# A fused attention and mixture-of-experts layer: weight loads on another queue, the first norm's root by Newton steps, the shared feed-forward placed anew

## The edit

- The seven weight pieces are loaded through ACT's DMA queue at places of their own in the timetable (WEIGHT_LOADS), no longer through SP's queue at its iterations 12 to 15; their conversions (WEIGHTS) stand later, by 3 to 8 units (6 to 7 for most of the first pieces).
- The root of the first norm isn't an ACT Sqrt any more: DVE makes a first guess from the bits (ln_guess), and GpSimd makes three Newton steps of four operations on 128 x 4 values (ln_apply). The pieces that finish batch 2 (FINISH_THIRD) stand earlier.
- The two float16 parts of a chunk's hidden rows are made by ACT and DVE (shared_parts), no longer by GpSimd.
- The list after the loop begins at k = -3 with a chunk, the index product (idx) and the first gathers follow there, the last three chunks stand at k = 9 to 11 (before: 33 to 37), the down products at k = 4 to 28 (before: 3 to 17 and 31 to 41). Fetches begin at k = 33, and a combine comes two k behind its fetch, not three.
- From tile 24 gate and up of a tile go into two banks in turn.

```diff
-    "ct0": (0, 11), "ct1": (0, 13), "wo0": (0, 13), "wo1": (1, 1), "ln_sqrt": (1, 4), "ln_apply": (1, 6),
+    "ct0": (0, 11), "ct1": (0, 13), "wo0": (0, 13), "wo1": (1, 1), "ln_guess": (1, 2), "ln_apply": (1, 4),
     "xt0": (1, 12), "x_high0": (1, 14), "xt1": (2, 0), "x_high1": (3, 3), "logits": (3, 8),
 }
 FINISH_THIRD = {
-    "ct0": (0, 11), "ct1": (0, 13), "wo0": (1, 1), "wo1": (1, 1), "ln_sqrt": (1, 4), "ln_apply": (1, 6),
-    "xt0": (1, 11), "x_high0": (1, 12), "xt1": (1, 12), "logits": (2, 0), "x_high1": (2, 4),
+    "ct0": (0, 9), "ct1": (0, 10), "wo0": (0, 13), "wo1": (0, 14), "ln_guess": (0, 15), "ln_apply": (1, 1),
+    "xt0": (1, 10), "x_high0": (1, 12), "xt1": (1, 12), "logits": (2, 0), "x_high1": (2, 4),
 }
 LAST_FINISH = {
-    1: ("ct0", "ct1"), 2: ("wo0", "wo1"), 3: ("ln_sqrt", "ln_apply"), 5: ("xt0", "xt1"), 6: ("x_high0", "x_high1"), 7: ("logits",),
+    -1: ("ot",), 1: ("ct0", "ct1"), 2: ("wo0", "wo1"), 3: ("ln_guess", "ln_apply"), 6: ("xt0", "xt1"), 7: ("x_high0", "x_high1"), 8: ("logits",),
...
-    ("w_high", 0): ((13, 2), (13, 3)), ("w_low", 0): ((13, 4), (13, 5)), ("w_high", 1): ((13, 5),), ("w_low", 1): ((13, 7),),
-    ("w_high", 2): ((13, 7), (13, 9)), ("w_low", 2): ((13, 9), (13, 11)),
-    ("w_high", 3): ((13, 14), (14, 0)), ("w_low", 3): ((14, 1), (14, 3)),
-    ("w_high", 4): ((14, 10), (14, 12)), ("w_low", 4): ((14, 12), (14, 14)),
-    ("w_high", 5): ((15, 0), (15, 2)), ("w_low", 5): ((15, 3), (15, 5)),
+    ("w_high", 0): ((13, 8), (13, 9)), ("w_low", 0): ((13, 10), (13, 11)), ("w_high", 1): ((13, 12),), ("w_low", 1): ((13, 14),),
+    ("w_high", 2): ((13, 15), (14, 0)), ("w_low", 2): ((14, 1), (14, 3)),
+    ("w_high", 3): ((14, 5), (14, 7)), ("w_low", 3): ((14, 8), (14, 10)),
+    ("w_high", 4): ((14, 12), (14, 14)), ("w_low", 4): ((14, 14), (15, 0)),
+    ("w_high", 5): ((15, 2), (15, 4)), ("w_low", 5): ((15, 5), (15, 7)),
+}
+WEIGHT_LOADS = {
+    ("w_load", 0): (12, 10), ("w_load", 1): (12, 10), ("w_load", 2): (12, 11), ("w_load", 3): (13, 12), ("w_load", 4): (14, 4),
+    ("w_load", 5): (14, 11), ("w_load", 6): (15, 9),
...
-DOWN_AT = {0: (3, 5, 7, 9), 1: (11, 13, 15, 17), 2: (31, 32, 34, 36), 3: (38, 39, 40, 41)}
-LATE_CHUNKS_AT = (-2, -2, -1, -1, 0, 1, 2, 3, 4, 33, 35, 37)
-FETCH_AT = range(34, 34 + NT - TILES)
-COMBINE_LAG = 3
+LEAD = 3
+CHUNKS_AT = (-3, -2, -2, -1, -1, 0, 1, 2, 3, 9, 10, 11)
+DOWN_AT = {0: (4, 5, 6, 7), 1: (8, 12, 13, 14), 2: (16, 17, 19, 20), 3: (22, 24, 26, 28)}
+GU_FROM = 24
+FETCH_AT = range(33, 33 + NT - TILES)
+COMBINE_LAG = 2
...
 def after_loop():
 
-    order = [("w_high", (len(WPIECES) - 1, p)) for p in range(WPIECES[-1])]
-    for k in range(-2, NR + 2):
-        order += [("w_low", (len(WPIECES) - 1, k + 2))] if k + 2 < WPIECES[-1] else []
+    order = []
+    last = len(WPIECES) - 1
+    for k in range(-LEAD, NR + 2):
+        for n, at in enumerate(CHUNKS_AT):
+            if at == k:
+                order += [("shared_gate", n), ("shared_up", n)]
+            if at == k and n > 0 and CHUNKS_AT[n - 1] >= k - 1:
+                order.append(("shared_parts", n - 1))
+            if at == k - 1 and CHUNKS_AT[n + 1:n + 2] not in ((k - 1,), (k,)):
+                order.append(("shared_parts", n))
+        p = k + LEAD
+        if p < WPIECES[last]:
+            order += [("w_high", (last, p)), ("w_low", (last, p))]
+        if k == -LEAD:
+            order += [("idx", 0)] + [("t_gather", j) for j in range(XRING)]
+        order += [(name, NG - 1 if name == "ot" else B - 1) for name in LAST_FINISH.get(k, ())]
...
+        def gu_bank(j):
+
+            return banks[7] if j >= GU_FROM and j % 2 else banks[0]
...
-                if i == NG - 4:
-
-                    sp.wait_ge(ready, TURN[("memory", B - 1)] + 1)
-                    for w in range(2):
-                        sp.wait_ge(split3[w], HC * B)
-                    sp.wait_ge(feat_ready, 2 * B)
-                    sp.dma_start(w_raw[:, 0:4 * FS].rearrange("p (c f) -> p c f", c=HC),
-                                 wguT[:, E * GU:FALL].rearrange("(c p) f -> p c f", p=P)).then_inc(ld_w[0], 16)
-                    rd = w_raw[:, WRAW[1]:WRAW[1] + NS * H].rearrange("p (f n) -> p f n", f=NS)
-                    sp.dma_start(rd[:, 0:NS - 1, :], wsdT[0:(NS - 1) * P, :].rearrange("(f p) n -> p f n", p=P)).then_inc(ld_w[1], 16)
-                    sp.dma_start(rd[0:frows(NS - 1), NS - 1, :], wsdT[(NS - 1) * P:FS, :]).then_inc(ld_w[1], 16)
-                    load_routed(2)
-                if i == NG - 3:
-                    sp.wait_ge(w_low, w_count(1))
-                    load_routed(3)
-                if i == NG - 2:
-                    for w in (4, 5):
-                        sp.wait_ge(w_low, w_count(w - 2))
-                        load_routed(w)
-                if i == NG - 1:
-                    sp.wait_ge(w_low, w_count(5))
-                    sp.dma_start(w_raw[0:FH, :], wdT).then_inc(ld_w[6], 16)
...
                 if j >= 1:
-                    pe.wait_ge(h_ready, j)
+                    pe.wait_ge(h_ready, j - 1 if j > GU_FROM + 1 else j)
+                if j == GU_FROM + 1:
+                    after_turn(pe, TURNS[-1])
                 for c in range(HC):
                     for p, (jx, jw) in enumerate(PASSES):
-                        ins = nc.tensor.matmul(ps_gu[:, 0:GU], xg[j % 2][:, jx, c, :], wr_sb[c][:, jw, bass.ds(expert[j] * GU, GU)],
+                        ins = nc.tensor.matmul(gu_bank(j)[:, 0:GU], xg[j % 2][:, jx, c, :], wr_sb[c][:, jw, bass.ds(expert[j] * GU, GU)],
...
+            def hidden_first(n):
+
+                R = frows(FEATURES[n][1])
+                act.wait_ge(up_taken, n + 1)
+                nc.scalar.activation(hid[n][0:R, 0, :], hfull[n % 2][0:R, :], ACT.Copy).then_inc(hid_high, 1)
+
+            def load_weights(w):
+
+                if w == 0:
+                    for t in range(2):
+                        act.wait_ge(split3[t], HC * B)
+                    act.wait_ge(feat_ready, 2 * B)
+                    nc.scalar.dma_start(w_raw[:, 0:4 * FS].rearrange("p (c f) -> p c f", c=HC),
+                                        wguT[:, E * GU:FALL].rearrange("(c p) f -> p c f", p=P)).then_inc(ld_w[0], 16)
+                elif w == 1:
+                    act.wait_ge(ready, TURN[("kt1", B - 1)] + 1)
+                    rd = w_raw[:, WRAW[1]:WRAW[1] + NS * H].rearrange("p (f n) -> p f n", f=NS)
+                    nc.scalar.dma_start(rd[:, 0:NS - 1, :], wsdT[0:(NS - 1) * P, :].rearrange("(f p) n -> p f n", p=P)).then_inc(ld_w[1], 16)
+                    nc.scalar.dma_start(rd[0:frows(NS - 1), NS - 1, :], wsdT[(NS - 1) * P:FS, :]).then_inc(ld_w[1], 16)
+                elif w < 6:
+                    if w == 2:
+                        act.wait_ge(ready, TURN[("memory", B - 1)] + 1)
+                    else:
+                        act.wait_ge(w_low, w_count((0, 2, 3)[w - 3]))
+                    c, half = divmod(w - 2, 2)
+                    nc.scalar.dma_start(w_raw[:, WRAW[w]:WRAW[w] + 4 * GU], wguT[c * P:(c + 1) * P, half * 4 * GU:(half + 1) * 4 * GU])\
+                        .then_inc(ld_w[w], 16)
                 else:
-                    nc.scalar.activation(gact[0:R, :], ps_gate[0:R, :], ACT.Silu, scale=1.0 / WSCALE).then_inc(act_done, 1)
+                    act.wait_ge(w_low, w_count(5))
+                    nc.scalar.dma_start(w_raw[0:FH, :], wdT).then_inc(ld_w[6], 16)
...
-                if name == "ln_sqrt":
-                    after_turn(act, ("wo1", b))
-                    act.wait_ge(init_v, 1)
-                    nc.scalar.activation(std[:, 0, tiles_of(b)], mv[:, tiles_of(b), 1], ACT.Sqrt, bias=eps_sb[:, 0:1])\
-                        .then_inc(std_ready, 1)
...
-            def hidden_parts(n):
-
-                R = frows(FEATURES[n][1])
-                pool.wait_ge(up_taken, n + 1)
-                nc.gpsimd.tensor_copy(hid[n][0:R, 0, :], hfull[n % 2][0:R, :]).then_inc(hid_high, 1)
-                pool.wait_ge(hid_high, n + 1)
-                nc.gpsimd.tensor_tensor(hid[n][0:R, 1, :], hfull[n % 2][0:R, :], hid[n][0:R, 0, :], ALU.subtract).then_inc(hid_low, 1)
...
-                    pool.wait_ge(scaled, b + 1)
-                    for t in range(TILES):
-                        row = x_sb[:, b * TILES + t, :]
-                        ins = nc.gpsimd.tensor_scalar(row, row, std[:, 1, b * TILES + t:b * TILES + t + 1], std[:, 2, b * TILES + t:b * TILES + t + 1],
-                                                      ALU.mult, ALU.add)
+                    pool.wait_ge(guessed, b + 1)
+                    v, y = std[:, 0, tiles_of(b)], std[:, 1, tiles_of(b)]
+                    for _ in range(3):
+                        link(nc.gpsimd.tensor_tensor(newton[:], y, y, ALU.mult))
+                        link(nc.gpsimd.tensor_tensor(newton[:], newton[:], v, ALU.mult))
+                        link(nc.gpsimd.tensor_scalar(newton[:], newton[:], -0.5, 1.5, ALU.mult, ALU.add))
```

(107 more changed lines are left out.)

## The program it belongs to

```python
q, k, v = x @ Wq.T, x @ Wk.T, x @ Wv.T          # rotary embedding on q and k
mem = phi(q) @ (phi(k).T @ v) / (phi(q) @ sum(phi(k)))   # phi = elu + 1
attn = softmax(q @ k.T / 4) @ v
g = sigmoid(gate)
x = layernorm(x + (g * mem + (1 - g) * attn) @ Wo.T)     # the first norm
scores = softmax(x @ gate_weight.T); top 2 of 8, shares normed
y = sum over the two experts of share * (silu(x @ w_gate.T) * (x @ w_up.T)) @ w_down.T
y = y + (silu(x @ sw_gate.T) * (x @ sw_up.T)) @ sw_down.T  # the shared part
out = layernorm(x + y)                                     # the second norm
```

## Baseline

| what | before |
|---|---|
| time, median of three | 520.91 us |
| profiled execution: its time, and its span | 516.85 us, 514.7 us |
| PE busy over the span | 442.4 us (86%) |
| DVE, ACT, POOL busy | 363.4, 307.6, 240.4 us |
| mean granted TensorE clock, share of full speed | 0.943 |
| attention loop ends, tiles begin | about 320 to 327 us |
| PE busy in 320 to 330 us | 5.91 us, granted clock 0.67 |
| PE busy in 330 to 460 us (sum of the stretches) | 123.17 of 130 us |
| PE busy in 460 to 480 us | 17.39 us, granted clock 0.91 |
| PE busy in 480 to 500 us | 10.55 us, its last product ends at 493.35 us |
| table loads at the first norm's root (L1044) and at the exponentials after it (L1136) | 4 and 3, 1283 ns each |
| one fetch of expert outputs on POOL (L1189) | 967 ns, 32 of them |
| gathers on POOL (L1176) | 968 ns each |

### One profiled run, no edit

How to read it: one execution, slowest core, us unless ns; L and a number is a source line. 1 busy time by engine, 2 the same in 40 slices (tenths; PEclk the granted TensorE clock), 3 DMA queues, 4 the chain that set the end, 5 groups by cost and what they waited for, 6 DMA issues and landing times.

```text
span 514.7 us, 8881 instructions
## 1 busy us (share of the span) xinstructions
PE 442.4 (86%) x2690; PEld 237.6 (46%) x2690; DVE 363.4 (71%) x839; ACT 307.6 (60%) x629; POOL 240.4 (47%) x260
## 2 busy tenths in 40 slices
PE   5479899999999999997898888798999999997820
PEld 2225343534445535343334332355687866775610
DVE  1878988677886878987795979273446674445985
ACT  0624798588896788873775868532646455442451
POOL 6128943377154881531120430683753343378752
PEclk9859999999999999999797999799999999998965
DMA  5999090900716407129412230200223344334555
GB/s 195 113 124 288 3 120 6 123 5 12 83 32 91 77 1 91 34 41 174 150 37 79 70 86 2 70 25 31 83 76 94 101 120 111 100 99 117 138 142 182
DMA packets 37039, 45.30 MB, mean 88 GB/s; under 512 B 6155, under 2 KB 32363, under 8 KB 36907
## 3 DMA queue, kind: packets, MB, share of 16 engines
q1 hardware_dynamic: 33251, 34.51, 32.9%
q0 software_dynamic: 3744, 10.23, 8.1%
HBM read 21.72 MB, written 10.22 MB: 62 GB/s over the span
## 4 chain that ended last, share of the span: by engine, by line
PE 59%; DVE 14%; POOL 7%; DMA 6%; ACT 5%; issue 5%; SPq 3%; POOLq 0%; ACTq 0%; DVEq 0%
PE bank L812 8%; PE bank L920 8%; PE bank L855 7%; PE bank L938 7%; PE bank L777 5%; PE bank L880 5%; PE bank L828 3%; PE bank L657 3%; DMA linear<-wguT 3%; DVE mx L1635 2%; PE bank L741 2%; SPq L564 2%; PE bank L652 2%; POOL work L1209 2%; PE bank L840 2%
## 5 line engine op out<-in xcount | busy, mean ns | idle before, releaser
L1635 DVE TENSOR_REDUCE mx<-bank 128x1 f32<-128x512 f32 x256 | 164.4, 682 | 32.4 <-PE bank L920 31.7
L1136 ACT ACTIVATE probs_w<-bank 128x512 f32<-128x512 f32 x256 | 143.5, 598 | 46.8 <-PE bank L938 46.5
L920 PE MATMUL bank<-stack 96*128 96x512 bf16 x256 | 98.3, 398 | 11.8 <-DMA stack<-work 10.4
L938 PE MATMUL bank<-stack 99*128 99x512 bf16 x256 | 97.1, 389 | 13.1 <-ACT probs_w L1136 12.4
L812 PE MATMUL bank<-probs_w,v_sb 128*32 128x512 f32 x512 | 70.8, 626 | 0.0
L920 PEld LDWEIGHTS bank<-stack 96*128 96x128 bf16 x256 | 25.7, 101 | 69.6 <-DVE mx L1635 37.1
L855 PE MATMUL bank<-work,stack 128*128 x276 | 49.5, 316 | 4.5 <-DVE stack L1525 2.7
L1009 ACT ACTIVATE stack<-bank 128x176 f32<-128x176 f32 x46 | 14.6, 317 | 59.0 <-PE bank L855 59.0
L938 PEld LDWEIGHTS bank<-stack 99*128 99x128 bf16 x256 | 24.9, 99 | 52.3 <-ACT probs_w L1136 40.4
L1237 POOL CAST mpart<-mneg 16x128 bf16<-16x128 f32 x16 | 4.5, 280 | 83.0 <-DVE mneg L1311 83.0
L880 PE MATMUL bank<-probs_w,stack 88*128 x276 | 38.4, 276 | 0.9 <-DVE stack L1531 0.9
(11 more groups left out here) (184 smaller groups left out, 806.7 us busy)
## 6 DMA issues: line engine op xcount, KB each, us to landing
stack<-work SPq DMA_DIRECT2D x96, 128.0 KB, 5.6
y_rows<-stack SPq DMA_DIRECT2D x46, 128.0 KB, 2.5
linear<-wguT SPq DMA_DIRECT2D x5, 704.0 KB, 6.2
xT_sb<-xT SPq DMA_DIRECT2D x4, 512.0 KB, 7.7
x_sb<-x SPq DMA_DIRECT2D x1, 2048.0 KB, 15.6
x_rows<-x_sb SPq DMA_DIRECT2D x4, 512.0 KB, 5.4
out<-x_sb SPq DMA_DIRECT2D x16, 128.0 KB, 3.1
linear<-wdT SPq DMA_DIRECT2D x1, 1408.0 KB
```

Source lines behind the costliest of these rows:

```text
L920: nc.tensor.matmul(banks[max_bank(n)][:, :], qk[0:KS, 0, i % RING, h, t * P:(t + 1) * P], qk[0:KS, 1, i % RING, h, :], start=True, stop=Tr ...
L938: nc.tensor.matmul(banks[bank][:, :], qk[0:KS + 3, 1, j % RING, h, t * P:(t + 1) * P], qk[0:KS + 3, 0, j % RING, h, :], start=True, stop=T ...
L1136: nc.scalar.activation(probs[:, n % 8, :], banks[score_bank(n)][:, :], ACT.Exp, scale=SCALE)\
L1635: nc.vector.tensor_reduce(mx[:, i % 2, h * TILES + t:h * TILES + t + 1], banks[max_bank(n)][:, :], AX_X, ALU.max)\
```

## A guess before measuring

PE was taken to bound the kernel nearly everywhere, with time to win where it idles or runs at low clock. Terms 11 + 1.5 + 4 + 5 - 5, about 16 us, took 520.9 to 505 us; 80% range 496 to 515.

## Measured

Slower: a run takes 4.4% more time than it did.

The changed kernel took 542.52 us (median of four, 540.95 to 544.1) against 520.12 us of the kernel before beside it. The ratio is 1.0435, with a 95% interval of 1.0384 to 1.0487. The forecast was 505 us. The profiled execution has a span of 539.1 us, where before had 514.7 us.

A forecast was written before the change was run, and what follows sets the result against it.

The forecast's parts named there:

- Newton's twelve small operations are off PE's path: First norm's root, moved from ACT to GpSimd: its twelve small operations were taken not to delay PE; no time charged.
- The first norm's two table loads leave ACT: 1 to 2 us in all: First norm in the loop: two table loads of 1283 ns leave ACT, where PE has little slack; 1 to 2 us gained.
- About 11 us from the early weights: Loop: earlier weight loads, used later, win back most of 8.4 us PE idle and some 5 us of half clock.
- The named way to slower: ACT's queue: seven loads' waits each stop exponentials 2 us; with GpSimd's longer tail, 525 us; chance of slower 0.06.
- Round 1's fetches begin 8 us behind PE's end, minus 5 us: After the loop: fetches start later, GpSimd needs 36 us, so round 1's begin about 8 us behind PE's end; 5 us lost.
- The 4 us at the join: Join after the loop: a chunk fills the 2.54 us in which PE waited for index work; 4 us with the clock.
- 5 - 5 = 0: After the join: chunk parts on ACT and DVE, earlier chunks and two banks gain 5 us; later fetches lose 5 us.

## Review

### Why the prediction was wrong

**The main cause: the first norm's root and its application on GpSimd, 23.9 us.** With the root back on ACT, the norm applied as row x scale + shift (mult, add) as before, and nothing else changed, the kernel took 518.6 us, against 542.5 us with the change and 520.4 us before. The 23.9 us have two parts: 6.3 us are the slower form of the application (with Newton kept and the application as (mult, add) the kernel took 536.2 us), and 17.6 us are the Newton steps in place of ACT's root (with the two small operations, 0.6 us a batch, that make the shift). GpSimd took 3.4 us for twelve linked operations on 128 x 4 values and 4.84 us for four applications that had taken 2.16 us. Behind them in its order stood the rest of k (what is left of the keys once their first bf16 part is taken off). ACT waited 7.20 us for it, the exponentials stood behind that wait in ACT's order, and PE stood idle 7.1 us and went on at a clock of 0.50. This came in each of batches 0 and 1 (9 us each, timed by the moment at which GpSimd begins to split the maxima of each of the loop's 16 groups), and in batch 2 as a late transfer of the maxima that held PE for 5.58 us.

**"Newton's twelve small operations are off PE's path" was the step that failed.** It was read from GpSimd's low busy share (47%), the very thing a share can't tell: the question is what stands behind the operation in that engine's order, and who waits for it or for its result. In the kernel before, the rest of k came first (141.13 us) and the application second; the new places exchange them. Following who waits for the pieces next to the moved one would have shown ACT, then the exponentials, then PE. Nor does the old order save it: with Newton two units later, behind the rest of k, the kernel took 538.2 us, since PE then waited 3.79 us for the normed rows themselves; with the root on ACT at that same place it took 513.8 us. So Newton with its application cost some 24 us at either place. I also took the new application, (subtract, mult), to cost what (mult, add) cost; it costs 2.2 times that.

**"The first norm's two table loads leave ACT: 1 to 2 us in all" counted time that PE had not lost.** In the kernel before, PE's only waits from 138 to 151 us, around the first pair of loads, are 0.32 and 0.18 us, both for DVE and none for ACT, and around the second pair they are 0.31 and 0.17 us. Only at the earlier place of the change did a root on ACT make PE wait, 1.9 us at each of batches 0 and 1. In the kernel before the load began at 209.30 us, right at the end of the exponentials of 208.20 + 1.09 us, took 1283 ns, and Sqrt began at 210.59 us, right behind it. The Trainium skill, page "ScalarE: Activation LUTs", section "What ACT_TABLE_LOAD costs", gives a load as about 1283 ns and a drain of about 1380 ns on top. The trace agrees on the load; the drain isn't seen here. A root on ACT costs 2.57 us of loads and 0.30 us of work; it was replaced by 3.4 us in an order where more hung on it.

**"About 11 us from the early weights" had the right mechanism and the wrong size: 6.8 us.** ACT's waits of 5.88 and 3.23 us for weights are gone after the change. With the root and its place put back, the kernel wins 6.8 us between groups 12 and 13 on the kernel before (17.0 against 23.8 us), and stays at that (4.7 us ahead at group 13, 4.9 at group 15). I had added idle time and half clock of both stalls. The second gave nothing more: from group 13 to 14 both kernels take 22.5 us, since other waits (1.72, 1.02 and 0.80 us) and a stretch of half clock stand there in place of the 2.56 us.

**The named way to slower did not come.** It had ACT's queue, with seven loads in it, stop the exponentials again and again, which with a longer tail of GpSimd was to give 525 us. With the root and its place put back the loads are still on that queue, and PE's longest wait between groups 12 and 13 is 0.56 us, where it was 5.15 us. The kernel was slower for a reason that the prediction put at nothing.

**"Round 1's fetches begin 8 us behind PE's end, minus 5 us" named the right resource and the wrong way it acts.** The fetches were to begin 28 us before PE's end (34 in the kernel before, the prediction says; its trace has 493.35 - 453.22 = 40.1). After the change they began 38.4 us before it, and those of round 1 2.9 us behind it, as before:

```profile
479.61 0.95 POOL L1195 DMA_INDIRECT v_sb<-y_rows,slot_sb  x1 [1.28 <-DMA y_rows<-stack]
...
516.59 1.46 PE L865 MATMUL bank<-probs_w,stack 88*128 x6 [1.25 <-DVE stack L1541]
...
520.91 0.96 POOL L1195 DMA_INDIRECT v_sb<-y_rows,slot_sb  x1 [5.99 <-DMA y_rows<-stack]
```

Fetches didn't run on behind PE; they slowed PE. GpSimd needs 3.75 us for two fetches and a gather and 2.5 us for two fetches, PE some 2.2 us for a tile. The combine, in which DVE adds up the fetched rows, stood only two places behind its fetch in the list and waited for it (10.4 us in ten waits with the root and its place put back), and the products of the next tile stood behind DVE. With root and place back and the combines four places behind, the kernel took 506.9 us, against 513.8 us with two places; 3.75 us of that are shown from the first fetch on by the two traces.

**The 4 us at the join came, the rest of the list gave them back.** With the root and its place put back, the first tile began 38.5 us after group 15's maxima were split, against 39.1 us before, with two more chunks (24 of 144 products) done ahead of it. These are worth some 5.7 us by the 34.3 us of all chunk products before, so the join won about 6 us (an estimate). From there to PE's last product that kernel took 156.6 us, against 152.9 us before with those two chunks still to do: about 9 us lost, where the prediction had 5 - 5 = 0. With the combines four places behind it took 149.7 us; 5.3 us of that difference lie behind the first fetch, where the two kernels differ, so more than half of the loss hung on the combines.

**What holds of the sum.** The change without its root and the root's place is a gain, 513.8 us against 518.3 us (ratio 0.9863, 0.979 to 0.993), where the forecast had 16 us for the whole. What the two banks and the chunk parts on ACT and DVE are worth by themselves wasn't tried.

### What to carry to other kernels

Before a piece of work moves to an engine with time to spare, or to another place in its order, look up what comes next in that order and who waits for it: 6 us more on an engine that is busy 47% of the time cost 9 us at each place, since ACT waited for the next operation with the exponentials behind it. Look up who waits for the piece's own result too: put behind that operation, the same work made PE wait for the normed rows instead. Take an operation's cost from a row with the same operators, not just the same shape. And when one engine issues slower than another consumes, put the consumer's waits so far behind in the order that they don't hold up the work of the fast one: moving one constant from 2 to 4 gave about 4 us by the two traces, and 6.9 us between the medians.

### What the runs showed of the hardware

- On GpSimd, tensor_scalar with two operators on 128 x 256 float32 values took 0.55 us in the forms (mult, add) and (add, mult), and 1.21 us in (subtract, mult) and (mult, subtract); in batch 2 one or two of the four took 1.3 to 2.0 us in every kernel with Newton, in either form. With the shift's sign already turned, the subtract isn't needed.
- A chain of operations on 128 x 4 values on GpSimd, each waiting for the one before by a semaphore, took 0.27 us a step (0.20 us the operation); in batches 2 and 3 one operation took 0.80 and 0.63 us.
- PE's three stalls of 7.08, 7.07 and 5.58 us in the changed kernel were each followed by products at a granted clock of 0.50, for some 5, 4 and 10 us; a product of 512 columns took 0.61 us there and 0.38 us elsewhere. So a stall of 7.1 us cost 9 us. The stall of 3.79 us with Newton two units later was followed by a clock of 0.50 too (152 to 157 us).
- Three transfers of 4 KB each landed 7.24 us after the last issue, with a load of 1408 KB issued some 4 us earlier on another queue; the median over all 48 such transfers was 2.1 us. The cause isn't isolated.
- Fetches by index on GpSimd, one right behind the other, took 0.95 us each (the median) and began every 1.25 us, in the kernel before and after.
